# The last projection and residual in blocks inside the transforms' loop, magnitude taps for the inner columns

## The edit

The last projection and residual move into layer1_planes, as 128 blocks of 1024 pixels. Sixteen blocks of image i-2 stand between the steps of the turn in which image i is mixed: six in the forward transform, two in the mix, eight in the inverse. Eight of the last image but one and all sixteen of the last one follow after the last transform. GpSimd's queue loads y and the 48 channels of cat into one of two buffers, TensorE multiplies (two products on rows 0 to 47 and 64 to 111, then two more that share one bank), VectorE adds in place, and GpSimd's queue stores from the same buffer. The mix uses two PSUM banks for its groups and not four, and the mask keeps one number for a row. The 3x3 taps, the mask's product and the selection cover the 90 inner columns and not all 128.

```diff
+BOX = 90
+BOX_AT = (SIDE - BOX) // 2
+PADW = BOX + 2
...
-        msk = sb("msk", [P, 18, SIDE])
...
-        ps_c = [ctx.enter_context(nc.psum_tensor(f"ps_c{q}", [P, 512], F32)) for q in range(4)]
+        ps_c = [ctx.enter_context(nc.psum_tensor(f"ps_c{q}", [P, 512], F32)) for q in range(2)]
+        ps_o = [ctx.enter_context(nc.psum_tensor(f"ps_o{q}", [P, PART], F32)) for q in range(2)]
+        w2 = sb("w2", [HI + C1, 2 * HALF])
+        oy = [sb(f"oy{q}", [P, BLOCK + PART]) for q in range(2)]
+        oc = [sb(f"oc{q}", [HI + C1, PART]) for q in range(2)]
...
+        ON_FORWARD = {2: 0, 7: 1, 12: 2, 17: 3, 22: 4, 27: 5}
+        ON_MIXED = {0: 6, 2: 7}
+        ON_INVERSE = {1: 8, 5: 9, 9: 10, 13: 11, 17: 12, 21: 13, 25: 14, 29: 15}
+        LATER = 2
+        def turns(forward, mixed, inverse, angles, blocks, eng):
+            forward(0, 0, None, None)
+            angles(None, 0, None)
+            forward(1, 32, None, None)
+            mixed(0, 1, None)
+            inverse(None, 0, 1, None)
+            forward(2, 64, 0, None)
+            mixed(1, 2, None)
+            inverse(0, 96, 2, None)
+            with eng.Fori(2, nb - 1) as i:
+                forward(i + 1, i * 64, i - 1, i - 2)
+                mixed(i, i + 1, i - 2)
+                inverse(i - 1, i * 64 + 32, i + 1, i - 2)
+            angles(nb - 2, None, None)
+            mixed(nb - 1, None, nb - 3)
+            inverse(nb - 2, (nb - 1) * 64, None, nb - 3)
+            angles(nb - 1, None, nb - 3)
+            inverse(nb - 1, (nb - 1) * 64 + 32, None, nb - 2)
+            blocks(nb - 2, (0, 1, 2, 3, 4, 5, 6, 7))
+            blocks(nb - 1, range(BLOCKS))
...
+        parts = ((slice(0, P), slice(0, P), slice(0, BLOCK), 0),
+                 (slice(P, P + HI), slice(0, HI), slice(BLOCK, BLOCK + PART), 0),
+                 (slice(P, P + HI), slice(HI, P), slice(BLOCK, BLOCK + PART), PART))
+        def turn_of(m, k):
+            if isinstance(m, int) and m == nb - 3:
+                k = (k - 6) % BLOCKS
+            elif isinstance(m, int) and m == nb - 2:
+                k = (k - 8) % BLOCKS
+            return m * BLOCKS + k
...
+            @block.gpsimd
+            def _(pool):
+                for at in (0, HI):
+                    pool.dma_start(w2[at:at + C1], w2T[0:C1, :]).then_inc(o_const, 16)
+                def load_block(m, k, q):
+                    px = k * BLOCK
+                    for ch, at, cols, lo in parts:
+                        pool.dma_start(oy[q][at, cols], yv[ch, m, px + lo:px + lo + cols.stop - cols.start]).then_inc(o_y[q], 16)
+                    pool.dma_start(oc[q][0:C1, :], catv[:, m, px:px + PART]).then_inc(o_c[q], 16)
+                    pool.dma_start(oc[q][HI:HI + C1, :], catv[:, m, px + PART:px + BLOCK]).then_inc(o_c[q], 16)
+                def store_block(m, k, q, n):
+                    px = k * BLOCK
+                    pool.wait_ge(o_added, m * (3 * BLOCKS) + 3 * n + (3 + SEED))
+                    pool.sem_inc(o_turn, 1)
+                    for ch, at, cols, lo in parts:
+                        pool.dma_start(ov[ch, m, px + lo:px + lo + cols.stop - cols.start], oy[q][at, cols]).then_inc(o_stored[q], 16)
...
+                    for n, k in enumerate(order):
+                        store_block(m, k, n % 2, n)
+                        if last and n >= BLOCKS - 2:
+                            continue
+                        pool.wait_ge(o_stored[n % 2], m * (24 * BLOCKS) + (48 * (n // 2) + 48))
+                        pool.sem_inc(o_turn, 1)
+                        if n < BLOCKS - 2:
+                            load_block(m, order[n + 2], n % 2)
+                        else:
+                            if n == BLOCKS - 2:
+                                pool.wait_ge(cat_out, m * 16 + 48)
+                                pool.sem_inc(o_turn, 1)
+                            load_block(m + 1, after[n + 2 - BLOCKS], n % 2)
+                pool.wait_ge(cat_out, 32)
+                pool.sem_inc(o_turn, 1)
+                for k in range(2):
+                    load_block(0, 6 + k if nb == 3 else k, k)
+                with pool.Fori(0, nb - 4) as m:
+                    image(m, False)
+                for m in range(nb - 4, nb):
+                    image(m, m == nb - 1)
+                for q in range(2):
+                    pool.wait_ge(o_stored[q], nb * (24 * BLOCKS))
...
+                def block_first(m, k):
+                    n = turn_of(m, k) if isinstance(m, int) else m * BLOCKS + k
+                    q = k % 2
+                    pe.wait_ge(o_c[q], (n * 16 if isinstance(n, int) else m * (16 * BLOCKS) + k * 16) - 16 * q + 32)
+                    pe.wait_ge(o_added, (n * 3 if isinstance(n, int) else m * (3 * BLOCKS) + k * 3) + SEED)
+                    pe.sem_inc(o_pe, 1)
+                    for h in range(2):
+                        mm = nc.tensor.matmul(ps_o[h][:], w2[HI * h:HI * h + C1, 0:P], oc[q][HI * h:HI * h + C1, :], start=True, stop=True)
+                    mm.then_inc(o_mm, 1)
+                def block_second(m, k):
...
+                    pe.wait_ge(o_added, (m * (3 * BLOCKS) + k * 3 if n is None else n * 3) + (1 + SEED))
+                    pe.sem_inc(o_pe, 1)
+                    for h in range(2):
+                        mm = nc.tensor.matmul(ps_o[0][HI * h:HI * h + HI, :], w2[HI * h:HI * h + C1, P:P + HI], oc[q][HI * h:HI * h + C1, :], start=True, stop=True, skip_group_check=True)
+                    mm.then_inc(o_mm, 1)
...
+                def angles(late, early, m):
+                    if m is not None:
+                        blocks(m, range(6))
+                def between_steps(n, m, points):
+                    if m is not None:
+                        if n in points:
+                            block_first(m, points[n])
+                        if n - LATER in points:
+                            block_second(m, points[n - LATER])
...
+                        group(16 + j, [(tap, mp[:, 4 * j + tap // 3:4 * j + tap // 3 + 4, tap % 3:tap % 3 + BOX]) for tap in range(9)])
+                        if m is not None:
+                            if j in ON_MIXED:
+                                block_first(m, ON_MIXED[j])
+                            if j - 1 in ON_MIXED:
+                                block_second(m, ON_MIXED[j - 1])
...
+                def add_first(m, k):
...
+                    q = k % 2
+                    dve.wait_ge(o_y[q], (m * (24 * BLOCKS) + k * 24 if n is None else n * 24) - 24 * q + 48)
+                    dve.wait_ge(o_mm, (m * (2 * BLOCKS) + k * 2 if n is None else n * 2) + (1 + SEED))
+                    for h in range(2):
+                        px = slice(PART * h, PART * h + PART)
+                        v.tensor_tensor(oy[q][:, px], ps_o[h][:], oy[q][:, px], ALU.add).then_inc(o_added, 1)
...
+                def add_second(m, k):
...
+                    dve.wait_ge(o_mm, (m * (2 * BLOCKS) + k * 2 if n is None else n * 2) + (2 + SEED))
+                    v.tensor_tensor(oy[q][:, BLOCK:], ps_o[0][:], oy[q][:, BLOCK:], ALU.add).then_inc(o_added, 1)
...
-                        s = slice(j * 512, (j + 1) * 512)
-                        v.copy_predicated(gm[:, 0, s], msk[:, 1 + 4 * j:5 + 4 * j, :].bitcast(U32).rearrange("p r w -> p (r w)"), gm[:, 1, s]).then_inc(mix_v, 1)
+                        box = gm[:, 0, j * 512:(j + 1) * 512].rearrange("p (r w) -> p r w", w=SIDE)[:, :, BOX_AT:BOX_AT + BOX]
+                        inside = msk[:, 1 + 4 * j:5 + 4 * j].unsqueeze(2).broadcast_to([P, 4, BOX])
+                        v.copy_predicated(box, inside.bitcast(U32), gm[:, 1, j * 4 * BOX:(j + 1) * 4 * BOX].rearrange("p (r w) -> p r w", w=BOX)).then_inc(mix_v, 1)
...
+                    mark(v.tensor_tensor(mp[:, 1:17, 1:BOX + 1], gm[:, 0, 0:FRAC].rearrange("p (r w) -> p r w", w=SIDE)[:, :, BOX_AT:BOX_AT + BOX], msk[:, 1:17].unsqueeze(2).broadcast_to([P, 16, BOX]), ALU.mult))
...
+                    between_steps(0, m, {0: ON_MIXED[0]})
```

More of the change, by code:

```diff
@@ L900, in _ @@
                     nc.vector.tensor_copy(bcur[:], ball[:, bass.ds(b, 1)]).then_inc(weights_set, 1)
[L903 to L987, removed]
@@ L1002, with layer1_planes @@
 TINY = 1e-30
-def layer1_planes(nc, x1, cat, consts, mixes, biases, mask, scratch, nb):
+def layer1_planes(nc, x1, cat, consts, mixes, biases, mask, scratch, y, w2T, out, nb):
     polar1, polar2, back1, back2 = scratch
     GROUPS = 24
+    C1 = cat.shape[1]
+    HI = P // 2
+    BLOCK = 8 * SIDE
+    PART = BLOCK // 2
+    BLOCKS = SIDE * SIDE // BLOCK
     with ExitStack() as ctx:
@@ L1030, in layer1_planes @@
         bias = sb("bias", [P, 5])
-        msk = sb("msk", [P, 18, SIDE])
+        msk = sb("msk", [P, 18])
         xp = sb("xp", [P, 32, SIDE])
@@ L1068, in layer1_planes @@
         turn = sem("pl_turn")
+        o_const = sem("o_const")
+        o_y = [sem(f"o_y{q}") for q in range(2)]
+        o_c = [sem(f"o_c{q}") for q in range(2)]
```

(109 more changed lines are left out.)

14 lines of the change are left out of this document (6 added, 8 removed).

## The program it belongs to

```python
x = x + _L0_conv_ref(_gn(x), ...)          # layer 0; its result is y below
x = x + _L1_conv_ref(_gn(x), ...)          # layer 1

def _forward(x, ...):                      # _L1_conv_ref, angle = 0.5
    alpha = math.cos(angle * math.pi / 2)
    H1, W1 = (int(H * alpha), int(W * alpha))        # 90 of 128
    x1 = _c1x1(x, conv1_w)                           # 192 -> 48 channels
    x_0, x_05, x_1 = ...                             # 16 channels each
    mask1 = zeros((H, W)).at[h0:h0 + H1, w0:w0 + W1].set(1.0)
    mask2 = 1.0 - mask1
    Fre = _frft2d(x_05, angle)
    mag, pha = (abs(Fre), angle(Fre))
    mag_out = _c1x1(_c3x3(mag * mask1, mag_s_w, mag_s_b) * mask1
                    + _c1x1(mag * mask2, mag_f_w, mag_f_b) * mask2, mag_w, mag_b)
    pha_out = _c1x1(pha, pha_w, pha_b)
    ifrft = abs(_frft2d(complex(mag_out * cos(pha_out), mag_out * sin(pha_out)), -angle))
    x_1o = ...                                       # rfft2 of x_1, mixed, irfft2
    x_0o = _c1x1(x_0, conv_0_w, conv_0_b)
    return _c1x1(concatenate([x_0o, ifrft, x_1o], axis=1), conv2_w)   # 48 -> 192
```

## The kernel as it stood

| | us |
|---|---|
| median of 3 runs | 8359.43 |
| lowest and highest | 8337.09 and 8361.80 |
| profiled execution, its own time | 8339.84 |
| span of the profiled execution | 8338.0 |
| transforms (about 6162 to 7685 us of the span) | 1523 |
| last projection (7685 to 8338 us) | 653 |

### One profiled run, no edit

The page is one execution under the profiler, slowest core; times in us unless marked ns, Lnnn a source line. Parts: engine busy times, 40 slices in busy tenths (PEclk is TensorE's granted clock), DMA queues, the critical chain, the costliest instruction groups (busy, mean ns, idle before and its releaser), DMA issues. The chain is left out here.

```text
span 8338.0 us, 211248 instructions
## 1 busy us (share of the span) xinstructions
PE 6754.7 (81%) x86718; PEld 3521.9 (42%) x86718; DVE 2820.0 (34%) x4866; ACT 2284.2 (27%) x4814; POOL 1143.7 (14%) x2116
## 2 busy tenths in 40 slices
PE   0399898989989988989889999996655888875887
PEld 0144444444444444444444444451123566543222
DVE  8522222222222222222222222220026776743444
ACT  0133332333333332333233323321113444431000
POOL 0022222222222222222222222220000000000000
PEclk9999999999999999999999999997777999987888
DMA  8699898989988989889989899988953434433999
GB/s 348 213 222 218 206 223 209 223 197 226 220 207 215 218 201 219 213 202 222 217 201 223 213 226 212 228 208 230 248 166 68 114 93 108 108 89 109 348 347 334
DMA packets 1082414, 1728.62 MB, mean 207 GB/s; under 512 B 196125, under 2 KB 858190, under 8 KB 1033294
## 3 DMA queue, kind: packets, MB, share of 16 engines
q1 hardware_dynamic: 957646, 1314.59, 63.0%
q0 software_dynamic: 100352, 274.89, 12.4%
q10 hardware_dynamic: 23552, 125.85, 4.4%
HBM read 601.98 MB, written 293.86 MB: 107 GB/s over the span
## 5 line engine op out<-in xcount | busy, mean ns | idle before, releaser
L473 PE MATMUL ps_cv<-pa,mats 32*32 32x260 f32 x67584 | 1691.5, 401 | 451.4 <-issue 318.0
L405 POOL DMA_DIRECT2D gp<-gq x2112 | 1143.5, 561 | 4472.9 <-DVE gq L680 3809.9
L497 PE MATMUL ps_out<-gp,wout 128*128 128x256 f32 (+1 forms) x8448 | 1526.3, 386 | 64.6 <-issue 64.0
L680 DVE TENSOR_TENSOR gq<-ps_cv,gq 128x260 f32<-128x260 f32 (+1 forms) x2176 | 753.9, 409 | 2229.9 <-PE ps_cv L473 2226.5
L473 PEld LDWEIGHTS ps_cv<-pa,mats 32*32 32x32 f32 x67584 | 882.8, 105 | 1339.6 <-issue 1122.1
L497 PEld LDWEIGHTS ps_out<-gp,wout 128*128 128x128 f32 (+1 forms) x8448 | 1062.8, 163 | 517.4 <-issue 296.8
L448 PE MATMUL ps_in<-xs,wcur 128*128 128x512 f32 x2048 | 1123.7, 672 | 28.7 <-DVE bcur L722 24.4
L584 ACT ACTIVATE gq<-ps_cv 128x260 f32<-128x260 f32 (+1 forms) x2176 | 645.7, 383 | 1543.8 <-PE ps_cv L473 1525.2
L561 ACT ACTIVATE ha<-ps_in,bcur 128x512 f32<-128x512 f32 x1024 | 652.0, 689 | 1246.9 <-PE ps_in L451 1246.9
L694 DVE TENSOR_TENSOR xr<-ps_out,xr 128x512 f32<-128x512 f32 (+2 forms) x400 | 270.5, 676 | 1706.4 <-PE ps_out L497 1692.1
L957 PE MATMUL ps_o<-oc,w 96*96 96x512 f32 x1024 | 537.1, 686 | 140.3 <-DMA oc<-cat_scratch 112.8
(11 more groups left out here) (147 smaller groups left out, 3620.4 us busy)
## 6 DMA issues: line engine op xcount, KB each, us to landing
pa<-ha SPq DMA_DIRECT2D x2048, 130.0 KB
gp<-gq POOLq DMA_DIRECT2D x2048, 130.0 KB
pa<-ha SPq DMA_DIRECT2D x2048, 129.5 KB
st_x<-x SPq DMA_DIRECT2D x32, 3072.0 KB, 9.7
yin<-y_scratch SPq DMA_DIRECT2D x64, 1536.0 KB, 9.3
oy<-y_scratch SPq DMA_DIRECT2D x64, 1536.0 KB, 14.6
out<-oo ACTq DMA_DIRECT2D x64, 1536.0 KB, 13.9
xs<-x SPq DMA_DIRECT2D x128, 512.0 KB, 4.8
```

Source lines behind the costliest of these rows:

```text
L405: pool.dma_start(gp[q][:, 2 * c + n, pos, 0:w], gq[pos:P:4, c, 4 * n:4 * n + 4, 0:w]).then_inc(g_in[c], 16)
L473: mm = nc.tensor.matmul(ps_cv[i][B * j:B * j + B, 0:w], mats[B * i:B * i + B, dr, 8 * k + u, :], pa[B * i:B * i + B, k, u, dr * W:dr * W + w],
L497: mm = nc.tensor.matmul(out[at, lo * n:(lo + 1) * n].rearrange("p (r qy w) -> p r qy w", qy=1 if tail else 2, w=PC), wout[:, a, P:P + Q] i ...
L680: ins = nc.vector.tensor_tensor(g, ps_cv[i][:, 0:w], g, ALU.mult)
```

## Timing with the edit

Slower: a run takes 1.5% more time than it did.

| | before | after |
|---|---|---|
| median of 4 runs, us | 8348.26 | 8480.87 |
| lowest and highest, us | 8322.70 and 8361.80 | 8456.09 and 8500.20 |
| span of the profiled execution, us | 8338.0 | 8498.6 |

The change made the kernel slower: ratio 1.0149, 95% interval 1.0127 to 1.0172, or 133 us.

What follows compares the result with a forecast made beforehand. It took TensorE to bound the loop and transfers the last projection: 8359 less 653 for that stage, plus 170 in the loop and 216 for the last blocks, is 8092 us; with idle time filled, 8060, range 7950 to 8180.

Steps and rivals of the forecast that it cites:

- A turn of the loop: Transform loop, per image: about 185 us instead of 153, from added matmuls and additions less narrower taps.
- transfers have room: Transforms before the last projection: TensorE busy 86%, VectorE 70%, DMA 43%, so TensorE bounds the loop and transfers do not.
- Engines: Loop, per image: TensorE gets 37 us of block matmuls, taps give back 9; VectorE gets 33 us beside its 108.
- the pace, 9 us a block: Behind the last transform: 8 us load, 6 store, 4 compute; 18 us for two blocks overlapped, 9 each.
- The sum: Whole kernel: 8359 - 653 + 170 + 216 = 8092 us; some additions fall into idle time, so 8060.
- The removed stage: End of the program: the last projection running alone, 653 us and bound by transfers, goes away.
- the blocks left over: Behind the last transform: 24 of the 128 blocks at 9 us each, 216 us in all.
- The taps: Mix, per image: narrower taps give TensorE back 9 us of 31.
- The way to slower that was named: GpSimd's queue cannot keep pace: 16 us a block, image 256 us, tail 384, total about 8690; slower given 0.05.

## Afterwards

### Why the prediction was wrong

The forecast was 8060 us, faster; it came out at 8481, slower by 1.5%. The main cause is that TensorE, which takes its work in order, now stands still inside the loop for the blocks' transfers. With every block multiplied and added from two buffers that were loaded once, and no other load or store of blocks, the kernel took 8064.0 us, with the whole change 8480.9: loads, stores and the waits for them are worth 417 us, three times the loss.

- **A turn of the loop: the step that failed.** It was put at 185 us in place of 153: 32 us for the engines' added work and nothing for transfers, because DMA was busy only 43% and "transfers have room". (The 153 us were 920 us by six images; the stretch holds 5.7 turns of 160.4 us. The added 32 us do not hang on this.) It measured 260.6 us against 160.4, so 100 us more, and 60 of them come with the transfers. The runs split the 100 us, each run taking one more thing away. The median is that of all executions, the other columns are of the one profiled, and with another order of taking away the shares could differ:

| kernel | turn, us | transforms, us | behind the last one, us | median, us |
|---|---|---|---|---|
| as changed | 260.6 | 2079 | 229 | 8480.9 |
| channels read from a tensor that is long ready | 242.5 | 1993 | 228 | 8398.7 |
| and stores from a tile that nobody waits for | 222.1 | 1873 | 199 | 8264.0 |
| and no stores | 211.1 | 1791 | 164 | 8152.5 |
| and no loads: engines alone | 200.7 | 1724 | 149 | 8064.0 |
| before the change | 160.4 | 1471 | 687 | 8348.3 |

- **Engines: nearly right.** The turn was to gain 32 us by TensorE's and VectorE's work, with the narrower taps counted in; with the transfers left out it gained 40. There a record of the blocks' products took 0.29 us, as put (147.0 us for 512 records of four turns). TensorE was busy 34 us longer in a turn, where 28 was put for products less taps, and idle 7 us longer: it stood 16 us of each turn for VectorE's additions (63.6 us in four).
- **Room is not readiness.** The transfer engines were at 62% in the turns, and still 60 us of a turn went with the transfers. The mean hides bursts: over 34 us of waiting at the beginning of one turn the share was 0.89. And a buffer is multiplied, added in place, stored, waited for, and loaded again, which GpSimd does in order for two buffers: 8.6 us a block behind the loop, where no transform runs. In the inverse transform the engines alone would ask for a block every 71.7/8 = 9.0 us, which leaves next to no slack; that the transforms' own products and transfers stretch the round beyond it is argued, not measured apart. The forecast had the pace, 9 us a block, but used it behind the loop only. Without the wait for landing a turn is about 20 us shorter, without the stores themselves about another 11 (the split of these two is rough: by the medians of all executions 135 and 112 us), without the loads another 10.
- **The data was not ready.** The blocks of a turn are those of the image two before, and the forecast put no wait for their channels. But that image's last planes are stored when the turn that uses them has begun, and TensorE stood 30 to 36 us before the first block in each of the five turns. Taking this dependence away won 18 us of a turn and 82 us in all (8398.7 us): less than the wait itself, because later blocks then waited more.
- **The sum.** The transforms were to gain 170 us and gained 608: 401 in the four turns that were measured, 201 in the fifth and the last steps, 6 ahead of them. The removed stage and the blocks left over came out as put: together 437 us less expected, 458 less measured (687 to 229 us). Behind the loop 8.6 us a block stand against the 9 that were put, partly by luck, since the terms were each off: a load took 5.7 us and not 8, a store 4.7 and not 6, the products and additions 5.7 and not 4, in the block looked at.
- **The taps: half right.** TensorE's time for them fell by 9 us an image as worked out, but the mix then waited for VectorE's selection and got 2.6 us shorter. The taps alone, with the last stage where it was, gave 8323.3 us: 23 us faster, not the 74 of eight times 9 us.
- **The way to slower that was named** was a queue that needs 16 us a block and a turn of 256 us. The turn did come to 261 us, or 16.3 us a block, but that agreement is chance. The queue ran at 8.6 us a block behind the loop with the same issues; in the four turns it stood 321 us until VectorE had added and 260 us until its own stores had landed. So each side waited for the other in order.

Two questions stay open: whether more than two buffers, with the results kept right, would win back these 60 us, which was not tried, and how much of them is the transforms' own bursts of transfers. Cutting one of those bursts, the store of an image's channels, from 2 MB to 128 KB with the wait for the channels gone gave 8422.3 us, no gain over 8398.7; the next burst then only began earlier.

A block's store is one transfer of 512 KB and two of 128 KB. The one of 512 KB landed 3.1 us after its issue, by the median of all 128. The Trainium skill's page "DMA: Bandwidth & Descriptors", section "Anatomy of one DMA — SWDGE (gpsimd) path", gives such a transfer about 2.0 us plus its bytes over 436 GB/s, and puts most of the 2 us down to the confirmation that the last byte has landed; by that fit 512 KB takes 3.2 us, an estimate, and the trace agrees, with 3.1 us. How much of the 3.1 us is that confirmation no run here shows.

A queue of their own did not keep the blocks' transfers clear of the others: a load of the channels let TensorE start 4 us after its issue behind the last transform, and nearly 14 us after it where SyncE's queue had begun its loads for the mix. The same page, section "Issuing engines are not separate DMA queues", says that transfers started by any engine run on the same 16 transfer engines and interleave; the 14 us agree with it. That a turn was still 11 us longer with the stores kept and nobody waiting for them fits too, but does not show it, since leaving the stores out also spares GpSimd 1.7 us of issuing for each block.

### What to carry to other kernels

Before work with transfers of its own is put between the steps of engines that work in order, find two things in the trace: when the data it needs has landed, counted to the end of the store and not of the computation, and how long one buffer's round trip is (compute, store, landing, load, landing) against the gap between two uses of it. A low mean DMA share answers neither, and hides the bursts in which a landing takes several times its median. An in-place buffer adds the store's landing to that round trip: here about 20 us of every turn were won when the load no longer waited for it.

### What the runs showed of the hardware that was not expected

- A long wait cost TensorE more than its length. The granted clock of the four turns was 0.96 before, 0.94 with the engines' work alone, and 0.85 with the change; the same products took 735.86/4 = 184 us of a turn with the change and 689.42/4 = 172 us without transfers. At the wait of 33.85 us the granted clock was 1.00 from 6859 to 6864 us, while TensorE still worked, 0.56 from 6864 to 6898 while it stood and 0.56 from 6898 to 6903 when it worked again, then 1.00. The block's pair of products right behind the wait took 2.08 us; at the full clock such a pair took 1.13. Behind the last transform, where the granted clock was 0.50 (1.2 GHz of 2.4), every pair took about 2 us.
- Products on rows 0 to 47 and 64 to 111 did run side by side: four records with a median of 0.69 us each filled 1.13 us at the full clock, 0.28 us a record.
